# Decoder layer on one core: a fixed order of score and value steps in the cross-attention, five VectorE tiles per unit, and a reordered tail

**Profiler page.** One profiled execution on the slowest core, in us unless ns is written; L12 is line 12 of the kernel. 1 busy time (PEld: TensorE's weight loads), 2 busy tenths in 40 slices (PEclk: granted clock), 3 DMA queues, 4 the chain that ended last, 5 costly groups with the idle time before them and its releaser, 6 DMA issues.

```text
span 1078.9 us, 14526 instructions
## 1 busy us (share of the span) xinstructions
PE 891.2 (83%) x5769; PEld 263.9 (24%) x5769; DVE 705.1 (65%) x861; ACT 786.9 (73%) x926; POOL 75.9 (7%) x80
## 2 busy tenths in 40 slices
PE   5766655638999999999999999999999999976796
PEld 3434514521111111111111111111111111115353
DVE  5656367444776775777577577577857757753666
ACT  2345016118999999999999999999999999970111
POOL 3743114100000000000000000000000000000000
PEclk9977767758999999999999999999999999996799
DMA  7343010015002300500410230040042000020000
GB/s 261 104 110 77 0 49 1 1 37 114 29 1 35 60 1 13 82 2 1 66 29 2 38 56 1 12 83 1 1 59 36 1 2 1 1 61 15 1 1 20
DMA packets 20572, 39.44 MB, mean 37 GB/s; under 512 B 3159, under 2 KB 17625, under 8 KB 18825
## 3 DMA queue, kind: packets, MB, share of 16 engines
q1 hardware_dynamic: 20500, 38.48, 16.5%
HBM read 32.01 MB, written 6.46 MB: 36 GB/s over the span
## 4 chain that ended last, share of the span: by engine, by line
ACT 44%; PE 24%; issue 17%; DVE 8%; POOL 3%; DMA 2%; SPq 0%; POOLq 0%; DVEq 0%; ACTq 0%
ACT prob L559 42%; PE ps L1188 8%; PE ps L1176 4%; PE ps L1046 2%; DMA k_dram<-shared 2%; PE ps L1201 1%; DVE prob L725 1%; POOL rs L427 1%; PE ps L1286 1%; PE ps L1208 1%; ACT osb L516 1%; PE ps L1265 1%; PE ps L1266 1%; POOL shared L420 1%; PE ps L1065 1%
## 5 line engine op out<-in xcount | busy, mean ns | idle before, releaser
L559 ACT ACTIVATE prob<-ps 128x1024 f32<-128x1024 f32 x752 | 697.5, 1061 | 30.2 <-PE ps L1176 29.6
L1188 PE MATMUL ps<-prob,vaug 128*9 128x512 f32 x3008 | 394.4, 596 | 0.0
L1176 PE MATMUL ps<-qaug,kbuf 64*128 64x512 bf16 x1632 | 290.5, 387 | 59.6 <-ACT prob L559 34.7
L1176 PEld LDWEIGHTS ps<-qaug,kbuf 64*128 64x128 bf16 x1632 | 69.0, 93 | 462.9 <-ACT prob L559 395.7
L863 DVE TENSOR_SCALAR ebits<-ps 128x1024 int32<-128x1024 f32 x64 | 78.4, 1225 | 120.7 <-PE ps L1176 120.7
L870 DVE SCALAR_TENSOR_TENSOR epoly<-state 128x1024 f32<-128x1024 f32 x64 | 78.2, 1221 | 13.4 <-PE ps L1188 13.4
L873 DVE SCALAR_TENSOR_TENSOR epoly<-epoly,ebits 128x1024 f32<-128x1024 f32 x64 | 78.4, 1225 | 2.2
L872 DVE SCALAR_TENSOR_TENSOR epoly<-epoly,state 128x1024 f32<-128x1024 f32 x64 | 78.4, 1225 | 2.2
L871 DVE SCALAR_TENSOR_TENSOR epoly<-epoly,state 128x1024 f32<-128x1024 f32 x64 | 78.4, 1225 | 2.2
L427 POOL TENSOR_TENSOR rs<-rs,minus_half 128x4 f32<-128x4 f32 (+1 forms) x8 | 11.9, 1482 | 916.1 <-DVE rs L668 865.7
L1188 PEld LDWEIGHTS ps<-prob,vaug 128*9 128x9 f32 x3008 | 44.7, 88 | 114.1 <-issue 89.9
(11 more groups left out here) (193 smaller groups left out, 624.1 us busy)
## 6 DMA issues: line engine op xcount, KB each, us to landing
kbuf<-k_dram SPq DMA_DIRECT2D x96, 204.0 KB
k_dram<-shared SPq DMA_DIRECT2D x17, 288.0 KB, 2.3
qaug<-q_dram SPq DMA_DIRECT2D x24, 64.0 KB
kbuf<-in_c_krows SPq DMA_DIRECT2D x8, 165.8 KB
kbuf<-in_ctxT SPq DMA_DIRECT2D x1, 960.0 KB, 8.1
kbuf<-in_ctxT SPq DMA_DIRECT2D x1, 898.0 KB, 10.0
kbuf<-in_ctxT SPq DMA_DIRECT2D x1, 768.0 KB, 7.3
q_dram<-qp SPq DMA_DIRECT2D x2, 384.0 KB, 2.4
```

The source lines that it names most:

```text
L559: act.activation(prob[:, i % RING, 2 * a:2 * a + 2, :], ps[:, 2 * (n % 3):2 * (n % 3) + 2, :], ACT.Exp, scale=1.0 / LOG2).then_inc(s("act_ ...
L1176: ins = mm(ps[:, 2 * (n % 3) + i, :], kbuf[half(i), u % 2, a, t * P:t * P + P], qaug[half(i), 2 * u + a, :], start=True, stop=True)
L1188: ins = mm(ps[32 * h:32 * h + DH + 1, 6 + u % 2, :], vaug[:, t, u % NHG * HG + h, :], mine, start=first, stop=last, skip_group_check=True)
```

**Old kernel.**

- median of 3 runs: 1075.6 us
- profiled execution, its own time: 1080.64 us
- its span in the trace: 1078.9 us
- TensorE matmul busy: 891.2 us (83%)
- ScalarE busy: 786.9 us (73%)
- VectorE busy: 705.1 us (65%)
- GpSimd busy: 75.9 us (7%)
- mean granted TensorE clock: 0.922 of full speed

**Computes.**

```python
x = layernorm(x + gated_linear_attention(x))
q, k, v = heads(x @ Wq + bq), heads(ctx @ Wk + bk), heads(ctx @ Wv + bv)     # 16 heads of 8
p = softmax(q @ k.T / sqrt(8) + mask * -1e9)                                # 1024 x 6404 per head
x = layernorm(x + (p @ v) @ Wo + bo)
g = sigmoid(x @ gate_w.T)                                                   # top 4 of 16, normalised
x = layernorm(x + shared_expert(x) + routed_experts(x, g))
```

**Modification.** VectorE gets 5 of the 51 tiles instead of 4, and its ten score steps stand at steps 12, 21, ..., 93 of the 102. TensorE then issues two score steps and one tile of sums in turn, 7 score steps ahead, also across the end of a unit; a VectorE tile's sums have their own turn in place of being issued together with those of a ScalarE tile. The ring of ScalarE's probability tiles grows from 3 to 4; `ebits` moves into the area `shared`. The zeroing of `wox`, which stands ahead of the loads of the late weights, moves from VectorE behind its last unit to GpSimd behind the scores of the unit before the last. In the tail the last unit is normalised first, and both projections are issued one behind the other, ahead of the transposes.

```diff
--- before.py
+++ after.py
@@ -36,7 +36,7 @@
 PAIRS = XH // 2
 NHG, HG = 4, 4
 GT = 3
-RING = 3
+RING = 4
 NG = KT // GT
 UNITS = NB * NHG
 SPLIT = 48
@@ -53,9 +53,11 @@
 POLY = (0.50996422, 0.31201604, 0.16661338, -0.00212521, 0.01353417)
 EXP_BIAS = (127.0 + math.log2(POLY[4])) * 2.0 ** 23
 MANTISSA, ONE_BITS, EXPONENT = 0x7FFFFF, 0x3F800000, 0x7F800000
-N_DVE = 4
+N_DVE = 5
 N_ACT = KT - N_DVE
-DVE_FIRST, DVE_EVERY, DVE_BEHIND = 5, 5, 4
+DVE_STEPS = tuple(12 + 9 * j for j in range(2 * N_DVE))
+DVE_SUMS = tuple((DVE_STEPS[2 * j + 1] + 5) // 2 for j in range(N_DVE))
+AHEAD = 7
 
 K_PART = (0, 0, 0, 1, 1, 2)
 Q_PART = (0, 1, 2, 0, 1, 0)
@@ -87,7 +89,6 @@
         vaug = sb("vaug", [P, KT, XH, DH + 1])
         prob = sb("prob", [P, RING, HG, 512])
         osb = sb("osb", [P, UNITS, TB])
-        ebits = sb("ebits", [P, 2, 512], I32)
         epoly = sb("epoly", [P, HG, 512])
         ctxT = kbuf[:, 0, :, :].rearrange("p a s -> p (a s)").bitcast(F32)
 
@@ -152,6 +153,7 @@
 
         carve = arena(shared[:, :])
         rden, dsel = carve(TB), carve(P)
+        ebits = carve(2, TB).bitcast(I32)
 
         carve = arena(slot0)
         win, vin, wout = (carve(NPS, P) for _ in range(3))
@@ -253,23 +255,20 @@
         }
         LAST = SKV - (KT - 1) * P
 
-        steps = []
-        for i in range(N_ACT):
-            steps += [(i, 0), (i, 1)]
-            j, rest = divmod(i - DVE_FIRST, DVE_EVERY)
-            if rest == 0 and 0 <= j < 2 * N_DVE:
-                steps.append((N_ACT + j // 2, j % 2))
+        steps, turns = [], []
+        for n in range(2 * KT):
+            done = sum(d < n for d in DVE_STEPS)
+            steps.append((N_ACT + done // 2, done % 2) if n in DVE_STEPS else divmod(n - done, 2))
+        for q in range(KT):
+            done = sum(d < q for d in DVE_SUMS)
+            turns.append(N_ACT + done if q in DVE_SUMS else q - done)
         NS = len(steps)
-        assert NS == 2 * KT
-        dve_sums = [DVE_FIRST + DVE_EVERY * (2 * j + 1) + DVE_BEHIND for j in range(N_DVE)]
 
         def where(t, a):
             return steps.index((t, a))
 
         def p_turn(u, t):
-            if t < N_ACT:
-                return u * KT + t + sum(k < t for k in dve_sums) + 1
-            return u * KT + dve_sums[t - N_ACT] + (t - N_ACT) + 2
+            return u * KT + turns.index(t) + 1
 
         block = ctx.enter_context(nc.Block())
 
@@ -384,10 +383,9 @@
                     maxima_rows(b, s("g_m_out"), s("g_m_in"))
 
             sp.dma_start(dsel[:, :], A["c_dsel"]).then_inc(s("in_dsel"), 16)
-            with sp.Fori(1, UNITS // 2) as v:
-                for slot in range(2):
-                    sp.wait_ge(s("k_slot_free"), v * 2 + (slot - 1))
-                    load_keys(v, slot, s(f"keys_in{slot}"))
+            for u in range(2, UNITS):
+                sp.wait_ge(s("scores"), (u - 1) * NS)
+                load_keys(u // 2, u % 2, s(f"keys_in{u % 2}"))
             sp.wait_ge(s("wox_zero"), 1)
             load("late")
             for b in range(NB):
@@ -452,6 +450,8 @@
                 rsqrt(2 * b + 2, NC)
 
 
+            pool.wait_ge(s("scores"), (UNITS - 1) * NS)
+            pool.memset(wox[:, :, :], 0.0).then_inc(s("wox_zero"), 1)
             for n in range(2 * NB):
                 rsqrt(2 * NB + n + 1, NC)
 
@@ -878,8 +878,6 @@
                     normalise(u - 1)
                 for j in range(2 * N_DVE):
                     exp_step(u * 2 * N_DVE + j)
-            dve.wait_ge(s("k_slot_free"), UNITS - 1)
-            dve.memset(wox[:, :, :], 0.0).then_inc(s("wox_zero"), 1)
 
             def add_attention(b):
 
@@ -889,9 +887,9 @@
                                        ps[:, 6 - 5 * b, :].rearrange("p (c d) -> p c d", c=NC), ALU.add))
                 layer_norm(b, 2 * NB + b + 1, "x2_ready")
 
+            normalise(UNITS - 1)
             dve.wait_ge(s("in_late"), 16 * len(loads["late"]))
             add_attention(0)
-            normalise(UNITS - 1)
             add_attention(1)
             for b in range(NB):
                 dve.wait_ge(s("rt_exp"), b + 1)
@@ -1209,30 +1207,24 @@
 
             pe.wait_ge(s("keys_in0"), LOAD)
             scored = 0
-            for i in range(UNITS * N_ACT):
-                u, t = divmod(i, N_ACT)
-                ahead = min(i + 2, UNITS * N_ACT - 1)
-                while scored <= ahead // N_ACT * NS + where(ahead % N_ACT, 1):
+            for q in range(UNITS * KT):
+                u, at = divmod(q, KT)
+                while scored < min(2 * q + AHEAD, UNITS * NS):
                     scores(scored)
                     scored += 1
-                if t == N_ACT - 1:
-                    pe.wait_ge(s("scores"), (u + 1) * NS)
-                    pe.sem_inc(s("k_slot_free"), 1)
-                    if u == UNITS - 1:
-                        project_attention(0, 6)
-                if t == 0 and u >= 2:
+                if at == 0 and u >= 2:
                     pe.wait_ge(s("rden"), u - 1)
-                sums(u, t, t == 0, t == N_ACT - 1 and t not in dve_sums)
-                if t in dve_sums:
-                    sums(u, N_ACT + dve_sums.index(t), False, t == N_ACT - 1)
-                if t == 0 and u:
+                sums(u, turns[at], at == 0, at == KT - 1)
+                if at == 0 and u:
                     if u == 1:
                         pe.wait_ge(s("in_dsel"), 16)
                     denominators(u - 1)
 
+            denominators(UNITS - 1)
             pe.wait_ge(s("act_exp"), 2 * UNITS * N_ACT)
-            pe.wait_ge(s("x2_ready"), 1)
-            denominators(UNITS - 1)
+            pe.wait_ge(s("dve_bits"), 2 * UNITS * N_DVE)
+            project_attention(0, 6)
+            project_attention(1, 1)
 
             def transpose_x2(b):
                 pe.wait_ge(s("x2_ready"), b + 1)
@@ -1249,7 +1241,6 @@
 
             transpose_x2(0)
             routing_logits(0)
-            project_attention(1, 1)
             transpose_x2(1)
             routing_logits(1)
```

**Effect.** The edit saved 4.1% of the run time.

The changed kernel takes 1032.6 us (median of 4 runs, 1032.22 to 1033.48) against 1075.9 us before (median of 4 runs, 1074.36 to 1081.08); the ratio is 0.959, 95% interval 0.9558 to 0.9623. It is faster, as forecast, and lies inside the range of 1022 to 1059 us, 6 us under the 1039 us named as likeliest.

A forecast was written before the change was run, and what follows sets the result against it. VectorE was to pace nine intervals of each cross-attention unit and ScalarE the other 20 steps; 23 us from the cross-attention and 14 us from the tail, together 37 us less, gave 1039 us, range 1022 to 1059.

The forecast's parts named there:

- 23 us from the cross-attention: Cross-attention: a unit takes 87 us, 3 less than before, about 23 us less in eight units.
- 14 us from the tail: Behind the last sums: 16 us to the end of the second projection instead of 30.9, some 14 us less after small delays.
- two ScalarE steps fewer per unit: Cross-attention: the change takes two ScalarE steps from every unit, 1.9 us a unit at the old pace of 0.957 us.
- the order might add some of ScalarE's waits: Cross-attention: if fixed beat and fourth buffer also remove ScalarE's waits, a unit falls to 85.3 us; not all expected.
- The prediction's own pace: Cross-attention: ScalarE's exponentials take 0.93 us each, 0.957 us a step with all waits.
- The 3 us a unit that were forecast: Cross-attention: a unit of 87 us against 90.0 us before, 3 less.
- the nine intervals between its ten steps: Cross-attention: VectorE paces these at 7.6 us each, 68.4 us a unit; ScalarE needs 7.4 us in each.
- The rest of a unit: Cross-attention: the other 20 ScalarE steps, outside the nine intervals, add 18.6 us to a unit.
- the projections: Tail: two projections of 6.3 us each, within the 16 us that remain behind the last sums.
- the copy and the denominators: Tail: about 3 us in all, of which the denominators are 1.7 us of matmul.
- The danger that was named: Cross-attention: late VectorE step holds one of three PSUM pairs; intervals 8.6 us, unit 96 us, kernel 1110 us; slower 0.03.

**Why the prediction was right, and where its steps were off.**

**The outcome.** Forecast were 1039 us out of 23 us from the cross-attention and 14 us from the tail; measured were 1032.6 us against 1075.9, and between the two traces 26.7 us from the cross-attention and 21.2 us from the tail. Both terms have the right sign and order; the tail was sized too small, and inside the cross-attention most of the gain came from another part of the change than the prediction had put first.

**The main cause in the cross-attention is the order of TensorE's work, not the fifth tile.** Of the 48.3 us between the traces of before and after, 23.1 go with the new order and its fourth buffer, 3.5 with the fifth tile, 21.2 with the tail and 0.5 lie ahead of the cross-attention. The prediction said that two ScalarE steps fewer per unit bring 1.9 us at the old pace, and that the order might add some of ScalarE's waits. With the new order and four VectorE tiles, at the very steps where they stood before, the kernel took 1034.3 us, the same as with five (ratios 0.9589 and 0.9590 to the kernel before); a unit went from 90.0 to 87.1 us. The prediction's own pace would have given it, as 94 ScalarE steps of 0.93 us without waits are 87.4 us. The fifth tile adds 0.55 us a unit. Put alone into the old order, with its sums at their old distance, it made the kernel slower, 1098.6 us with units of 92.3 us. The 3 us a unit that were forecast (3.5 measured) were thus near the truth as a sum, but the fifth tile's part was 0.55 us and not 1.9, and the order's 2.9 us.

What the order does can be read in the traces. Before, the sums of a VectorE tile were issued right behind those of a ScalarE tile. From TensorE's timeline of the kernel before:

```profile
456.07 1.05 PE L1188 MATMUL ps<-prob,vaug 128*9 128x512 f32 x8
456.93 1.04 PE L1188 MATMUL ps<-epoly,vaug 128*9 128x512 f32 x8
457.90 0.60 PE L1176 MATMUL ps<-qaug,kbuf 64*128 64x512 bf16 x4
```

and from ScalarE's timeline of the kernel before, around the same place:

```profile
431.52 26.01 ACT L559 ACTIVATE prob<-ps 128x1024 f32<-128x1024 f32 x28 [0.15 <-PE ps L1176]
458.39 18.55 ACT L559 ACTIVATE prob<-ps 128x1024 f32<-128x1024 f32 x20 [0.87 <-PE ps L1176]
```

For 1.83 us no score was written, ScalarE used up what lay ready, and it stood for 0.87 us. That came with three of a unit's four VectorE tiles, 2.6 of the 2.8 us that ScalarE waited in a unit. With two score steps and one tile of sums in strict turn the scores come evenly: with four VectorE tiles ScalarE ran 206 exponentials in a row without a gap. The fourth buffer has little part in it: the changed kernel with three took 1035.8 us (ratio 0.9591), and a unit 0.25 us more. The strict turn and the 7 score steps that TensorE now runs ahead were not tried apart.

**VectorE as the new pace: as forecast.** The prediction gave an exponential on VectorE 7.6 us and said that VectorE would pace the nine intervals between its ten steps. They are 7.63 us each, back to back, and ScalarE, 99% busy, waits about 0.2 us at some of VectorE's turns, three times and 0.6 us in the unit that ends at 508 us. The rest of a unit took 17.9 us against a forecast of 18.6. This is also why the fifth tile brings so little: it takes 1.9 us of steps from ScalarE, but moves the bound to VectorE's own round of ten exponentials (76.2 us) and the 10.3 us of normalising and of waiting for TensorE (5.6 us) at a unit's end, 86.5 us in all.

**The tail: the mis-sized term is the projections.** From the end of the last sums to the end of the second projection the prediction counted 16 us, of which 12.6 us were two projections at the 6.3 us that each took before; it was 9.1 us (939.3 to 948.4), with both in 7.31 us, and 1.8 us for the copy and the denominators in place of about 3. The old durations carried the lower clock in them. Before the change, TensorE stood 7.5 us waiting for the weights, and this is what it was granted there and over the first projection (the first two windows) and over the second (the last two; kernel before, granted clock in the third column from the end):

```profile
966.40:974.00 7.60, 0.14 (x1) 0.17 (x2) 0.20 (x1) 0.00 (x0) 0.00 (x0) 0.68 0.71 213
974.00:980.00 6.00, 6.00 (x31) 6.00 (x32) 0.49 (x1) 0.00 (x0) 0.00 (x0) 0.56 0.00 0
...
986.00:992.00 6.00, 5.31 (x19) 3.90 (x19) 4.39 (x3) 0.60 (x1) 0.00 (x0) 0.51 0.00 0
992.00:998.00 6.00, 5.28 (x29) 5.09 (x27) 0.87 (x2) 0.00 (x0) 0.00 (x0) 0.63 0.00 0
```

and in the changed kernel, over the same work (the first two) and right behind it:

```profile
939.30:945.00 5.70, 4.89 (x38) 4.41 (x39) 4.39 (x3) 0.00 (x0) 0.00 (x0) 1.00 0.00 0
945.00:951.00 6.00, 3.82 (x35) 3.60 (x33) 4.59 (x17) 0.00 (x0) 1.01 (x1) 1.00 0.00 0
951.00:957.00 6.00, 3.21 (x14) 2.50 (x12) 3.50 (x15) 0.60 (x1) 1.01 (x1) 0.56 0.00 0
957.00:963.00 6.00, 5.32 (x13) 3.26 (x14) 3.16 (x29) 2.82 (x5) 0.00 (x0) 0.50 0.00 1
```

The Trainium skill says it so, in "TensorE: Matmul & The Clock Gate", section "Part 1: The HAM clock gate": "the default state is throttled, and activity releases the throttle." This case's traces agree: 0.56 behind the idle stretch, 1.00 over the projections where there was none. The lower clock did not leave the tail, though: in the changed kernel it comes behind the projections, 0.56 and 0.50 from 951 to 963 us, where TensorE waits for the layer norms and then goes on to the routing. What the change is seen to save by the clock lies ahead of that, in the projections and in the denominators (1.72 us before, 1.13 after).

Each part of the tail has its price, measured from the last sums to the transposes of the second block, which start 16.6 us behind them in the changed kernel and started 35.6 us behind them before. With the zeroing ahead of the weight loads put back on VectorE, so that the weights land late again, it is 26.3 us (kernel 1044.9 us, ratio 0.9677); with late weights and, in the wait for them, 34 matmuls whose results nobody reads 23.4 us; with early weights and the old order of the tail (the first block's layer norm ahead of the last unit's normalising) 22.3 us (kernel 1040.1 us, ratio 0.9644). So the early weights are worth 9.7 us, 2.9 of them by the clock alone, and the order 5.7 us. The weights landed 9.6 us behind the last sums in that run and 7.5 us behind them before the change, so a part of the 9.7 us was not there to be won. The remaining 3.6 of the 19.0 us were not taken apart by a run. Before the change the second projection ran on the lower clock too, 6.48 us, and with early weights and the old order it took 3.82 us: 2.7 us that neither undone part brings back. In the time of the whole kernel the added matmuls could not be told from nothing, as their four runs spread over 9 us.

**The danger that was named** (a late VectorE step holds one of three PSUM pairs and stalls both engines, 1110 us) did not come with this change, but it is real: five VectorE tiles in the old order took 1098.6 us. There VectorE waited 40.2 us in all for sums that still read its own tile, TensorE waited 20.6 us (from 300 to 930 us) for VectorE to take up a pair's scores, and ScalarE waited 57.7 us for scores. In the changed kernel VectorE waits 0.0 us at that place.

**TensorE's busy share was no sign that nothing was left.** It was 92% in the cross-attention before and is 96% now, with the same 83 us of matmuls in a shorter unit. The Trainium skill, "Trainium Kernel Development and Optimization", section "Performance Expectations", warns that "matmul busy time (the `TensorMatrix` row) is a bad metric for how close a kernel is to roofline, because matmuls are pipelined." How close this kernel is to roofline no run here shows; the traces show that 92% did not keep 3.5 us from going out of each unit's 90.

**What to carry to other kernels.**

When two engines share the scores of a third, look at how evenly the third hands them out before moving work between the two: an even order here was worth 2.9 us a unit, moving a tile 0.55 us on top, and moving it in the old order, with its sums at their old distance, cost 2.3 us. A duration read behind an idle stretch of TensorE has the granted clock of that place in it; look the clock up before putting the duration into a sum for a kernel in which the idle stretch is gone. Loads that wait for a small operation should have that operation on an engine that is free, not behind the last work of the busiest one.

**What the runs showed of the hardware that was not expected.**

The same 128x128 matmuls in f32 took 0.20 us each behind TensorE's wait (32 in 6.4 us, granted clock 0.56) and 0.114 us without it (64 in 7.31 us, clock 1.00). 34 matmuls whose results nobody read kept the clock at 1.00 through the wait and took the projections back from 10.20 to 7.38 us, though the kernel as a whole was not shown to gain by it. Its four runs differ by 9 us, and with their granted clock: 1036.4 and 1037.2 us at a mean of 0.930, 1043.9 and 1045.5 us at 0.923 and 0.922.
